# The weighed sums of an attention kernel in two slots of a turn instead of four, with a buffer of exponentials for 16 heads

**Profiler page.** How to read it: one execution, slowest core, us unless ns; L and a number is a source line. 1 busy time by engine, 2 the same in 40 slices (tenths; PEclk the granted TensorE clock), 3 DMA queues, 4 the chain that set the end, 5 groups by cost and what they waited for, 6 DMA issues and landing times. The chain is left out here.

```text
span 1578.5 us, 31028 instructions
## 1 busy us (share of the span) xinstructions
PE 1344.0 (85%) x9441; PEld 978.0 (62%) x9441; DVE 1130.5 (72%) x2653; ACT 867.2 (55%) x1670; POOL 598.1 (38%) x1087
## 2 busy tenths in 40 slices
PE   4899999989999999459997388889998469999997
PEld 2677677667777676336775266666666346666665
DVE  3787788757887778359997277777776167777775
ACT  1677777666666665347775146666665243333332
POOL 5010111235777676734342656667754200000000
PEclk9999999999999999769999599999999579999999
DMA  6333341122222221134453422222211120000100
GB/s 211 121 95 98 101 128 34 41 48 48 60 60 60 60 54 45 40 107 134 140 152 92 115 53 56 60 62 62 53 41 25 48 93 1 21 21 22 32 14 13
DMA packets 113930, 107.27 MB, mean 68 GB/s; under 512 B 21328, under 2 KB 93328, under 8 KB 113552
## 3 DMA queue, kind: packets, MB, share of 16 engines
q1 hardware_dynamic: 105600, 89.89, 20.6%
q0 software_dynamic: 4672, 11.54, 2.4%
q10 hardware_dynamic: 3536, 4.34, 0.8%
HBM read 47.40 MB, written 37.36 MB: 54 GB/s over the span
## 5 line engine op out<-in xcount | busy, mean ns | idle before, releaser
L979 DVE TENSOR_REDUCE ab_neg_max<-ab_ps_max 128x2 f32<-128x512 f32 (+1 forms) x448 | 299.5, 687 | 96.1 <-PE ab_ps_max L678 60.8
L850 ACT ACTIVATE ab_probs<-ab_ps_exp 128x512 f32<-128x512 f32 (+1 forms) x512 | 271.3, 543 | 112.7 <-PE ab_ps_exp L658 56.3
L678 PE MATMUL ab_ps_max<-k_blocks,ab_q_stack 128*128 128x512 f32 x448 | 211.9, 475 | 24.4 <-DMA k_blocks<-ab_k_stack 16.6
L660 PE MATMUL ab_ps_exp<-ab_q_shift,k_blocks 128*128 128x256 f32 x768 | 204.6, 322 | 4.6 <-ACT ab_probs L850 4.5
L979 DVE TENSOR_REDUCE c_neg_max<-c_ps_max 128x2 f32<-128x512 f32 (+1 forms) x192 | 128.0, 687 | 57.0 <-PE c_ps_max L683 29.5
L1561 ACT ACTIVATE e_hidden<-e_ps_h 128x512 f32<-128x512 f32 (+1 forms) x104 | 62.0, 597 | 180.4 <-PE e_ps_h L1447 158.0
L660 PEld LDWEIGHTS ab_ps_exp<-ab_q_shift,k_blocks 128*128 128x128 f32 x768 | 144.4, 192 | 20.6 <-ACT ab_probs L850 7.0
L850 ACT ACTIVATE c_probs<-c_ps_exp 128x384 f32<-128x384 f32 x256 | 120.9, 487 | 64.1 <-PE c_ps_exp L658 59.9
L678 PEld LDWEIGHTS ab_ps_max<-k_blocks,ab_q_stack 128*128 128x128 f32 x448 | 85.5, 192 | 64.6 <-DVE ab_neg_max L979 38.9
L1424 POOL TENSOR_TENSOR e_rstd<-e_var_eps,e_neg_half 128x4 f32<-128x4 f32 x8 | 8.1, 1010 | 307.4 <-DVE e_var_eps L1640 307.4
L1475 PE MATMUL e_ps_y<-e_scaled,e_w_out 128*128 128x512 f32 (+1 forms) x208 | 107.4, 599 | 10.6 <-DVE e_scaled L1772 10.6
(11 more groups left out here) (338 smaller groups left out, 3520.3 us busy)
## 6 DMA issues: line engine op xcount, KB each, us to landing
routing_slots_x<-ab_zeros SPq DMA_DIRECT2D x64, 284.0 KB, 3.2
e_w_raw<-in_r_weights SPq DMA_DIRECT2D x23, 514.5 KB, 4.2
k_blocks<-ab_k_stack SPq DMA_DIRECT2D x64, 128.0 KB, 2.6
k_blocks<-c_k_stack SPq DMA_DIRECT2D x64, 128.0 KB
e_x_in<-routing_slots_x SPq DMA_DIRECT2D x23, 256.0 KB, 2.6
routing_slots_y<-e_y_rows SPq DMA_DIRECT2D x23, 256.0 KB, 2.0
k_blocks<-ab_k_stack SPq DMA_DIRECT2D x128, 32.0 KB, 2.0
after_stage<-ab_y_out SPq DMA_DIRECT2D x32, 128.0 KB
```

Source lines behind the costliest of these rows:

```text
L660: ins = pe.matmul(bank[:, kt * S:kt * S + S], keys, m.q_shift[:, b.r, G, :], start=(kt == 0), stop=True, skip_group_check=True)
L678: ins = pe.matmul(bank, queries, blocks, start=True, stop=not causal, skip_group_check=True)
L850: act.activation(m.probs[:, h % (2 * WG), 0:b.layer.EW], ps_exp[:, h % 2, 0:b.layer.EW], ACT.Exp, scale=SCALE).then_inc(exp_done, 1)
L979: dve.tensor_reduce(m.neg_max[:, qt, GH * G + heads.start:GH * G + heads.stop], ps_max[:, n % 2, :].rearrange("p (h k) -> p h k", h=nh), A ...
```

**Timings so far.**

| what | busy us | share of the span |
|---|---|---|
| TensorE matmul (PE) | 1344.0 | 85% |
| TensorE weight load (PEld) | 978.0 | 62% |
| VectorE (DVE) | 1130.5 | 72% |
| ScalarE (ACT) | 867.2 | 55% |
| GpSimd (POOL) | 598.1 | 38% |
| L979 reduce of the maxima, layers a and b | 299.5, 448 times, mean 687 ns | |
| L850 exponentials, layers a and b | 271.3, 512 times, mean 543 ns | |
| wait of a TensorE weight load (L678) for the reduce, 60 to 680 us | 32.2, 74 times, longest 1.9 | |

**Task.**

```python
# the attention of one of the three attention layers (a: hd=4; b, c: hd=8, causal)
q = (x @ Wq.T).reshape(16, 256, 16, hd)     # 16 sequences, 256 positions, 16 heads
k, v = ...                                  # likewise
energy = einsum('nqhd,nkhd->nqkh', q, k)
att = softmax(energy / scale, axis=2)       # layers b and c: causal mask before it
out = einsum('nqkh,nkhd->nqhd', att, v)     # the weighed sum that the change moves
return out.reshape(16, 256, 16 * hd) @ Wo.T + bo

x = _layernorm(x + attention_a(x))
x = _layernorm(x + (causal attention b and mixture of 8 experts, top 2)(x))
x = _layernorm(x + attention_c(x))
x = _layernorm(x + (gated mixture of 16 experts, top 4, and a shared one)(x))
```

**Modification.** Groups 0 and 1 of a sequence are weighed one behind the other in slot 13 (before: slots 9 and 13), groups 2 and 3 in slot 5 of the next turn (before: slots 2 and 5). The buffer of exponentials holds 16 heads instead of 8, and the exponential of a group waits for the weighed sum of the same group one sequence back, four groups instead of two. The products themselves stay as they are.

```diff
--- before.py
+++ after.py
@@ -171,7 +171,7 @@
         self.k_stack = sb("k_stack", [P, 4, S], F32R)
         self.q_stack = sb("q_stack", [P, RING, 4, S], F32R)
         self.q_shift = sb("q_shift", [P, RING, 4, S], F32R)
-        self.probs = sb("probs", [P, 2 * WG, 2 * S])
+        self.probs = sb("probs", [P, H, 2 * S])
         self.out_t = sb("out_t", [P, 2, S])
         self.neg_max = sb("neg_max", [P, NT, H])
         self.x_in = sb("x_in", [P, RING, NT, D])
@@ -282,7 +282,7 @@
 
 SLOTS = {
 
-    "weigh": (9, 13, 2, 5),
+    "weigh": (13, 13, 5, 5),
     "turn_max": 0, "turn_x": 2, "project_qk": 4, "turn_out": 7, "project_v": 6, "stack_k": 9, "turn_norm": 11, "stack_q": 12, "project_out": 14,
 
     "copy_x": 2, "copy_hi": 4, "copy_out": 5, "copy_v": 6, "copy_k": 9, "copy_norm": 11, "copy_q": 12,
@@ -529,8 +529,7 @@
                 if positive(count := b.local().counted(H // 2, h // 2)):
                     pool.wait_ge(masked, count)
                 pool.tensor_tensor(m.carry[:], m.neg_half[:], m.neg_half[:], ALU.add)
-                place = h % (2 * WG)
-                blocks = m.probs[:, place:place + 2, :].rearrange("p h (k q) -> p h k q", k=2)[:, :, :, 0:P]
+                blocks = m.probs[:, h:h + 2, :].rearrange("p h (k q) -> p h k q", k=2)[:, :, :, 0:P]
                 pool.affine_select(blocks, blocks, pattern=[[0, 2], [0, 2], [1, P]], compare_op=ALU.is_ge, fill=0.0, base=0,
                                    channel_multiplier=-1).then_inc(masked, 1)
 
@@ -636,9 +635,9 @@
                         h = WG * group + g
                         lhs = layer.v_ones[:, b.r, kt, window(h):window(h) + STRIP]
                         if causal and kt == 1:
-                            rhs, q0 = m.probs[:, h % (2 * WG), S:S + P], P
+                            rhs, q0 = m.probs[:, h, S:S + P], P
                         else:
-                            rhs, q0 = m.probs[:, h % (2 * WG), kt * S:kt * S + S], 0
+                            rhs, q0 = m.probs[:, h, kt * S:kt * S + S], 0
                         ins = pe.matmul(ps_out[STRIP * g:STRIP * g + STRIP, group // SHARE, q0:S], lhs, rhs, start=(kt == 0 and group % SHARE == 0),
                                         stop=(kt == NT - 1 and group % SHARE == SHARE - 1), skip_group_check=True)
                 ins.then_inc(weighed, 1)
@@ -845,9 +844,9 @@
             def exp(b, h):
                 act.wait_ge(exp_scored, b.counted(H, h + 1))
 
-                if positive(count := b.counted(NWG, h // WG - 1)):
+                if positive(count := b.counted(NWG, h // WG - 3)):
                     act.wait_ge(weighed, count)
-                act.activation(m.probs[:, h % (2 * WG), 0:b.layer.EW], ps_exp[:, h % 2, 0:b.layer.EW], ACT.Exp, scale=SCALE).then_inc(exp_done, 1)
+                act.activation(m.probs[:, h, 0:b.layer.EW], ps_exp[:, h % 2, 0:b.layer.EW], ACT.Exp, scale=SCALE).then_inc(exp_done, 1)
 
             def copy_out(b):
                 act.wait_ge(weighed, b.counted(NWG, NWG))
```

**After the run.** The kernel needs nearly the same time, 0.35% more.

The changed kernel took 1584.62 us (median of 8 runs, 1582.95 to 1587.36), the one before 1578.33 us (8 runs); the ratio is 1.0035, 95% interval 1.0022 to 1.0047. It is 6 us slower, where 24 us less were forecast. The profiled execution took 1583.96 us, its span is 1582.2 us.

The account below looks back on a forecast made before the run. The prediction took TensorE to bound the attention stages. Two merges a turn at 0.36 us over 48 turns gave 35 us at most, of which about 70%, 24 us, would arrive: 1555 us, range 1542 to 1573.

Parts of the forecast that it names:

- TensorE sets the pace, so what leaves its stream shortens the turn: Attention layers a and b: TensorE, busy 153.30 and 149.78 of 160 us, limits the turn; removing its work shortens it.
- the condition, that VectorE might take TensorE's place: Attention stages: work leaving TensorE shortens the turn unless VectorE, at 80%, becomes the limit instead.
- A merge saves 0.36 us: Two groups of weighed sums back to back change matmul kind once: 0.36 us per merge, 35 us at most over 48 turns.
- the 0.27 us behind a group: On TensorE, the price of changing matmul kind after a group of 16 matmuls into 32-column strips: 0.27 us.
- About 70% arrives: Of the at most 35 us saved by merges over three layers, about 70% shortens the kernel: 24 us.
- ScalarE's wait for old weighed sums goes away: On ScalarE, the wait for old weighed sums disappears, an offset to the losses; no size given.
- In layer a bare slots wait for the reduce: Layer a slots that lose their group take TensorE 0.57 us against a 0.69 us reduce, so it waits some 0.12 us.
- The projection's wait in slot 6 is covered: In slot 6 the projection's wait for its operand is hidden by the longer slot 5; no size given.
- The way to slower was a starved VectorE, a wait of 0.69 us for each pair: Each burst starves VectorE, TensorE then waits 0.69 us more: net 0.33 us in 96 places, 1611 us; chance of slower 0.08.

**Why the prediction was wrong.**

**The main cause.** The kernel became 0.35% slower because groups 0 and 1 were put together in slot 13. That pair alone, with everything else as before, made it 0.50% slower (interval 0.30 to 0.70%); the pair of groups 2 and 3 alone changed nothing (0.9996), nor did the larger buffer alone (1.0006). With the first pair moved on to slot 15 and nothing else altered, the changed kernel ran at 0.9973 of the time before (interval 0.9962 to 0.9984). By layers the change cost 8.8 us in b (290.6 to 299.4) and 1.2 in a, and gained 5.0 in c; the first pair alone cost 7.0 in b and 3.7 in c and gained 3.3 in a; the second alone cost 7.2 in b and 3.1 in a and gained 6.3 in c. The end of layer b is uncertain by some 4 us, since the larger buffer alone moved it by 3.7.

**How slot 13 costs time.** A turn of layers b and c has two parts. In slots 2 to 13 the maxima are scored and reduced, and in layer b VectorE is busy there for 14.34 of 15.32 us. In slots 14 to 1 it is busy for 2.19 of 4.89 us. That VectorE sets the length of the first part, and not TensorE, which is busy for 14.63 us of it, is borne out from both sides. With the first pair alone merged TensorE has 0.49 us less to do there, and the part is 0.19 us shorter; with the other pair merged too TensorE has another 0.35 us less, and the part stays at 15.13 us. In the kernel before with the router's logits read earlier on VectorE, VectorE has 0.65 us less to do in an early turn, and the part is 0.63 us shorter; in a later turn it has 0.06 us less, and the part is 0.05 us shorter. In the changed kernel the same earlier read took 0.67 us from VectorE and 0.34 us from the part, so there VectorE is not all of it. Group 0, then, left a part in which it had cost little. It arrived behind the last maximum, and there TensorE has 0.66 us more to do (4.51 to 5.17) and the part is 0.66 us longer. A turn of layer b became 0.47 us longer, one of layer c in its second half 0.40 us longer. The converse was seen too: with all four groups in slots 2 to 13, turns of layer b fell by 0.38 us (20.21 to 19.83), though layers a and c lost far more. The Trainium skill, "Perfetto Trace Analysis", section "Optimization Strategy", says that a kernel may have several regimes with different most-contended engines and that interleaving them may help. This trace agrees within a single turn: the change moved work from the regime of VectorE, where it was hidden, into the other.

**Place or length of the burst.** Both pairs are bursts of 1.5 us in layers b and c, and 1.9 us in a. Without a merge, groups 0 and 1 in slots 13 and 15 took 0.9985; merged in slot 15 with groups 2 and 3 as before 0.9997; merged in slot 13 1.0050. So two groups behind the last maximum do no harm in sum by themselves; it is the pair ahead of the chain that carries the loss. In layer c the chain is plain to see: sums in slot 13, stacked queries, copy, transposed maxima took 3.20 us before and 3.86 us with the pair at its head; in slot 15 the pair fills the 0.79 us for which TensorE had waited for the copy. In layer b the place counts in the later turns, where slots 14 to 1 take 5.7 to 6.4 us with the pair in slot 13 and 5.48 us with it in slot 15. In its early turns it hardly does (5.55 and 5.48 us), and the length of the burst has a share: with the groups apart in 13 and 15 they take 5.26 us.

**The prediction, step by step.**

- *TensorE sets the pace, so what leaves its stream shortens the turn.* This step failed. It was read from windows of 160 us, in which VectorE had 80% and TensorE 94 to 96%. An average over a whole turn hides that in layer b VectorE has 94% of three quarters of it. TensorE's busy share did not tell the limit: it was 95% in that part too, and 0.84 us less of TensorE's work there gave 0.19 us. The prediction had named the condition, that VectorE might take TensorE's place, and set it aside for the mean of 80%.
- *A merge saves 0.36 us.* The mechanism is there, the size was too large. The pair held TensorE for 1.87 us against 2.00 us for two groups in layer a, and is entered once instead of twice (0.09 us), so it saves about 0.22 us, 21 us over 96 merges and not 35. In layers b and c the pair holds it for 1.44 us against twice 0.79, which saves 0.14 us. The term that was off is the 0.27 us behind a group. The prediction took the 16 matmuls to follow each other evenly in 45 ns, so that nearly all of the 0.32 us behind the last of them was the price of a change of kind. They start in fours about 0.22 us apart, so most of the 0.32 us belongs to the last four, and another group of strips waits for it too. What a merge saves behind a group is 0.13 us (2.00 less 1.87) in layer a. The Trainium skill, "TensorEngine Tiling (Array Packing)", section "Key Properties", says that a change of tiling mode drains TensorE. The trace agrees in kind: the next full-width product starts 1.00 us after a group of strips, against 0.86 us when another group follows.
- *About 70% arrives.* In sum nothing arrived. The busy time of TensorE did fall by 11.9 us, and it turned into waits.
- *ScalarE's wait for old weighed sums goes away.* There was none to go: in the trace before, no wait ahead of an exponential ends with a weighed sum, and the larger buffer alone gave 1.0006.
- *In layer a bare slots wait for the reduce.* This was right: merging groups 2 and 3 alone raised TensorE's waits for the reduce in that layer from 3.3 to 6.3 us and lengthened it from 270.0 to 273.1 us. Also, the stretch from slot 8 to slot 0 there is closed by a chain of key copy and eight transfers of 8.0 us, before and after.
- *The projection's wait in slot 6 is covered.* It was; its 5.3 us are gone in layer b. But group 2 had covered another wait that the prediction did not look for, that of the transpose of x for the router's logits, which rose from 2.0 to 11.0 us. With the logits read earlier on VectorE in the changed kernel, that wait was gone, the wait for the reduces rose from 8.4 to 18.6 us, and the time stayed at 1.0043. So most of it was a symptom of VectorE's load and not a cause. It is no clean proof, because the earlier read itself costs about 3 us behind layer b; within layer b it gained 2.9 us.
- *The way to slower was a starved VectorE, a wait of 0.69 us for each pair.* The direction came true, the mechanism did not: VectorE was not starved in slot 13, it had little to do behind the last maximum, and only one of the two pairs cost time.

**What stays open.** In layer c VectorE is busy for 80% of slots 2 to 13 (12.02 of 15.01 us with the first pair alone merged), so what makes that part give back only 0.25 us (14.71 to 14.46) is less clear than in layer b. In the first half of layer c a turn takes 20.87 us with groups 0 and 1 in slots 9, 13 or 15, together or apart, and 20.6 us once group 2 has moved from slot 2 to slot 5; what closes this loop was not found. So the gain of 5.0 us of layer c as a whole (294.1 to 289.1 us) is measured but not explained, nor is its loss with all groups in slots 2 and 5. Why one VectorE operation of the routing takes 0.85 us in twelve turns of layer b and 0.29 us when the logits are read earlier is open as well; in an early turn of that layer it is worth most of 0.6 us.

**What to carry to other kernels.**

Before work is moved in a pipelined turn, cut the turn at the points where an engine's work begins and ends, and read each engine's busy share in each part; a mean over turns can show two engines at 80 and 95% though each is the limit in a part of its own. Work of a non-limiting engine costs little where another engine is the limit (here 0.49 us less of it gave 0.19 us) and is paid in full elsewhere (0.66 us for 0.66), unless it fills a wait. So take a merge's saving only after asking which of the two parts the merged block lands in, and whether a chain of copies starts behind it. If it must stand in the serial part, put it behind the start of that chain, in the wait.

**What the runs showed of the hardware.**

The matmuls into four strips of 32 columns start four at a time: within 0.02 us of each other in the trace before, and the next four, of 256 columns each, 0.22 us later. So groups that follow each other directly take 0.86 us for 16 matmuls in layer a, and 0.65 us in layers b and c (1.51 less 0.86), where half of them are only 128 columns wide. A full-width product behind a group starts 1.00 us after the group's start in layer a, 0.14 us later than another group would, and with 0.09 us on entry a merge saves about a tenth of two groups. A VectorE operation on the same 128x128 elements (L1024) took 0.85 us in one order of VectorE's work and 0.29 us in another. The granted clock did not enter: 1.00 in all windows of a turn shown, 0.949 over the span before and 0.947 after.
